# A cross-attention block and a recurrent block on one Trainium2 core: the last recurrence begun ahead of the second kept-back stage's mixes, and three sorts of stores moved to another queue

### Which function is being tuned?

```python
# block 0: cross-attention (16 heads of 32) and an MLP (512 -> 2048 -> 512)
h  = x + softmax(q(ln1(x)) k(ctx)^T / sqrt(32), masked) v(ctx) @ cproj + cproj_b
x0 = h + gelu(ln2(h) @ fc) @ proj                       # the block's output
# block 1: recurrent time mixing (32 heads of 16) and a channel-mixing FFN
xa = ln(x0);  sx = shifted(xa) - xa                     # shift along the positions
xxx = tanh((xa + sx*maa_x) @ maa_w1) -> 5 low-rank terms
xk, xw, xv, xr, xg = xa + sx * (maa_stack + xxx)
w = exp(-exp(time_decay + tanh(xw @ td_w1) @ td_w2))
r, k, v, g = xr@Wr.T, xk@Wk.T, xv@Wv.T, silu(xg@Wg.T)
# per head, state s of 16 x 16, over 112 positions:
#   out = r . (u*k v^T + s);   s = k v^T + w*s
x1 = x0 + (groupnorm(out) * gn_w + gn_b) * g @ Wo.T
xc = ln(x1);  sx2 = shifted(xc) - xc
kk = relu((xc + sx2*mix_k) @ Wfk.T)^2;  rr = sigmoid((xc + sx2*mix_r) @ Wfr.T)
result = x1 + rr * (kk @ Wfv.T)
```

### Which lines change?

Seven edits, in the order of the kernel:

1. The table `AHEAD`: the FFN products of k = 2 are made from step 12 on (before from step 14), its transposes at step 10 (before 13); one FR product instead of four FK products stands ahead of the sum of step 14, and seven products instead of eight are left after the last sum.
2. TensorE makes all four gate products of group 3 and then `last_cols(1)` (before: between the second and third of them); ScalarE likewise.
3. The additions of `last_add` go from GpSimd to VectorE (`last_out`).
4. The stores of keys, values and receptance go from GpSimd's queue to ScalarE's, in all groups: the store of block e-1 is issued behind the copy of block e. GpSimd keeps the stores of the decays and all loads.
5. ScalarE repeats the decays of steps 0 and 1 of group 3 ahead of the receptance copies (before: behind the third and fourth of them); in the other groups behind all four copies and stores.
6. In the last recurrence, from step 4 on, ScalarE and not VectorE copies the start state into S's first column, after the sum of step i-4.
7. `last_mixes(1)` goes from the end of `pre(3)` to ahead of step 4 of the last recurrence; `last_out`, `last_stats(2)` and `last_mixes(2)` stand one or two steps earlier.

```diff
-         10: [("fv", 1, 0), ("fv", 1, 1)], 11: [("fv", 1, 2), ("fv", 1, 3)],
-         13: [("ln", 2)], 14: [("fk", 2, at) for at in range(4)],
-         RS: [(kind, 2, at) for kind in ("fr", "fv") for at in range(4)]}
+         10: [("ln", 2), ("fv", 1, 0), ("fv", 1, 1)], 11: [("fv", 1, 2), ("fv", 1, 3)],
+         12: [("fk", 2, 0), ("fk", 2, 1)], 13: [("fk", 2, 2), ("fk", 2, 3)], 14: [("fr", 2, 0)],
+         RS: [("fr", 2, at) for at in range(1, 4)] + [("fv", 2, at) for at in range(4)]}
...
                     else:                                  # TensorE, pre(3)
-                        channels_out(names, w, mixed[4], any_bank, hi=2)
+                        channels_out(names, w, mixed[4], any_bank)
+                        piece_done(g, PRE_P[3])
                         last_cols(1)
-                        channels_out(names, w, mixed[4], any_bank, lo=2)
-                        piece_done(g, PRE_P[3])
...
-                        if i == 8:                         # GpSimd, last recurrence
-                            last_add(0)
+                        if i == 7:
                             last_store(0)
-                        elif i == 11:
+                        elif i == 9:
                             last_stds(2)
-                        elif i == 15:
-                            last_add(1)
+                        elif i == 13:
                             last_store(1)
...
-                for e in range(E):                         # GpSimd, and so for P 2 and P 3
-                    evacuated(pool, ("P", g, 1, e))
-                    store(g, 1, e)
...
+                if p == NG - 1 and i >= 4:                 # ScalarE, repeat_decays
+                    act.wait_ge(summed, i - 3)
+                    nc.scalar.activation(S_last[i % 4][:, :, 0], s0[:, i, :], ACT.Copy).then_inc(first_set, 1)
...
+            def store(g, j, e):
+                evacuated(act, ("P", g, j, e))
...
+                act.dma_start(dst.rearrange("b p t -> p b t"), HT[:, e, :].rearrange("p (b t) -> p b t", b=GB)
+                              ).then_inc(e_out[e], 16)
...
                 for j in (2, 3):                           # ScalarE, pre(g)
+                    if j == 3 and g == NG - 1:
+                        act.wait_ge(mix_ready, MIXES * (g + 1))
+                        repeat_decays(g, 0)
+                        repeat_decays(g, 1)
                     for e in range(E):
...
                         nc.scalar.activation(HT[:, e, :], tile(name)[:, 0:T], ACT.Copy).then_inc(freed(name), 1)
-                        if j == 3 and e >= 2:
+                        if e > 0:
+                            store(g, j, e - 1)
+                    store(g, j, E - 1)
+                    for e in range(E):
+                        if j == 3 and e >= 2 and g < NG - 1:
                             act.wait_ge(mix_ready, MIXES * (g + 1))
                             repeat_decays(g, e - 2)
...
-                    last_keys(2)                           # ScalarE, after the last step
-                    last_gate(2, 0, 2)
+                        elif i in (13, 14):
+                            last_keys(2, 2 * (i - 13), 2 * (i - 13) + 2)
+                    last_gate(2)
                     nc.scalar.activation(ahead[:, :], epsc[:, :], ACT.Sqrt)
                     group_std(p)
-                    last_gate(2, 2)
...
-                    own.step(nc.vector.tensor_copy(S[:, :, 0], s0[:, i, :]))
+                    if not last or i < 4:
+                        own.step(nc.vector.tensor_copy(S[:, :, 0], s0[:, i, :]))
...
-                    if k == NG - 1:                        # VectorE, last_out
-                        evacuated(dve, name)
-                        nc.vector.tensor_tensor(last_rows(k, b), last_rows(k, b), RR[b], ALU.add).then_inc(ffn_ready, 1)
+                    evacuated(dve, name)
+                    nc.vector.tensor_tensor(last_rows(k, b), last_rows(k, b), RR[b], ALU.add).then_inc(ffn_ready, 1)
...
-                if g == NG - 1:                            # VectorE, end of pre(3)
-                    last_mixes(1)
...
                     for i in range(RS):                    # VectorE, last recurrence
-                        if i in (7, 8):
-                            last_out(0, 2 * (i - 7), 2 * (i - 7) + 2)
-                        elif i == 11:
+                        if i == 4:
+                            last_mixes(1)
+                        elif i in (6, 7):
+                            last_out(0, 2 * (i - 6), 2 * (i - 6) + 2)
+                        elif i == 9:
                             last_stats(2)
                         elif i in (12, 13):
                             last_out(1, 2 * (i - 12), 2 * (i - 12) + 2)
-                        elif i == 14:
+                        if i == 12:
                             last_mixes(2)
```

More of the change, by code:

```diff
@@ L277, in build @@
         wrep_ready = sem("wrep_ready")
+        first_set = sem("first_set")
         scan_step = sem("scan_step")
@@ L977, in last_std @@
                                             -1.0, ALU.mult, ALU.mult).then_inc(shift_ready, 1)
[L979 to L982, removed]
             def last_store(k):
@@ L1096, in _ @@
                 for e in range(E):
-                    evacuated(pool, ("P", g, 1, e))
-                    store(g, 1, e)
-                for e in range(E):
                     pool.wait_ge(decay_ready, g * E + e + 1)
                     store(g, 2, e)
-                for e in range(E):
-                    evacuated(pool, ("P", g, 2, e))
-                    store(g, 3, e)
                 pool.wait_ge(w_out, 64 * (g + 1))
@@ L1111, in _ @@
                     last_std(1)
-                for e in range(E):
-                    evacuated(pool, ("P", g, 3, e))
-                    store(g, 0, e)
                 for e in range(E):
@@ L1316, in last_gate @@
                     nc.scalar.activation(RR[b], tile(name)[0:LQ, :], ACT.Sigmoid).then_inc(freed(name), 1)
+            def store(g, j, e):
+                evacuated(act, ("P", g, j, e))
+                if j == 2:
+                    dst = v_d[g * P:(g + 1) * P, :].rearrange("(b h) (j t) -> b (h j) t", b=GB, t=LQ)[
+                        :, e * P:(e + 1) * P, :]
+                else:
+                    dst = rkw_d[g * P:(g + 1) * P, :, :, :].rearrange("(b h) i s t -> b (h i) s t", b=GB)[
+                        :, e * P:(e + 1) * P, 1 if j == 1 else 0, :]
+                act.dma_start(dst.rearrange("b p t -> p b t"), HT[:, e, :].rearrange("p (b t) -> p b t", b=GB)
+                              ).then_inc(e_out[e], 16)
             def pre(g):
@@ L1329, in pre @@
                     nc.scalar.activation(HT[:, e, :], tile(name)[:, 0:T], ACT.Copy).then_inc(freed(name), 1)
+                    if e > 0:
+                        store(g, 1, e - 1)
+                store(g, 1, E - 1)
                 name = ("TD", g)
@@ L1360, in pre @@
                 for e in range(0 if g == NG - 2 else E - (g < NG - 1)):
-                    if g == NG - 1 and e == 2:
-                        last_cols(1)
                     name = ("P", g, 4, e)
@@ L1365, in pre @@
                     nc.scalar.activation(GT[:, e, :], tile(name)[:, 0:T], ACT.Silu).then_inc(freed(name), 1)
+                if g == NG - 1:
+                    last_cols(1)
             for e in range(E):
@@ L1399, in _ @@
                             last_gate(0, 2 * (i - 4), 2 * (i - 4) + 2)
[L1400 to L1404, removed]
+                        elif i in (8, 9):
+                            last_keys(1, 2 * (i - 8), 2 * (i - 8) + 2)
+                        elif i in (10, 11):
+                            last_gate(1, 2 * (i - 10), 2 * (i - 10) + 2)
+                        if i == 10:
                             last_norm(2)
-                        elif i == 13:
+                        elif i == 11:
                             last_cols(2)
-                    last_keys(2)
-                    last_gate(2, 0, 2)
+                        elif i in (13, 14):
+                            last_keys(2, 2 * (i - 13), 2 * (i - 13) + 2)
+                    last_gate(2)
                     nc.scalar.activation(ahead[:, :], epsc[:, :], ACT.Sqrt)
                     group_std(p)
-                    last_gate(2, 2)
                     for b in range(GB):
@@ L1511, in scan_unit @@
                     dve.wait_ge(wrep_ready, p * RS + i + 1)
+                    if last and i >= 4:
+                        dve.wait_ge(first_set, i - 3)
                     part = S[:, (stage - 1) * JH:stage * JH, :].rearrange("p j t -> p (j t)")
```

2 lines of the change are left out of this document (1 added, 1 removed).

### Where does the old version spend its time?

One profiled execution on the slowest core, in us unless ns is written; L12 is line 12 of the kernel. 1 busy time (PEld: TensorE's weight loads), 2 busy tenths in 40 slices (PEclk: granted clock), 3 DMA queues, 4 the chain that ended last, 5 costly groups with the idle time before them and its releaser, 6 DMA issues.

```text
span 1715.6 us, 21288 instructions
## 1 busy us (share of the span) xinstructions
PE 1617.9 (94%) x8000; PEld 869.7 (51%) x8000; DVE 1178.4 (69%) x1853; ACT 666.8 (39%) x1552; POOL 277.6 (16%) x369
## 2 busy tenths in 40 slices
PE   8999999899999999999999999999799997998978
PEld 4555555455555555555555545555455543444433
DVE  1232200567997995669988956699899765999841
ACT  2566311235664322256662232466442223213221
POOL 1000000132111001222110012221130122034020
PEclk9999999999999999999999999899999999999989
DMA  8020022052211224431122243510122334232131
GB/s 279 1 60 25 19 76 97 29 170 72 60 41 52 67 97 142 128 106 47 39 69 71 74 134 110 150 47 9 47 91 98 120 90 132 74 108 79 39 123 46
DMA packets 76884, 142.26 MB, mean 83 GB/s; under 512 B 16768, under 2 KB 26880, under 8 KB 76784
## 3 DMA queue, kind: packets, MB, share of 16 engines
q1 hardware_dynamic: 63104, 105.78, 19.1%
q0 software_dynamic: 11776, 31.70, 6.5%
q10 hardware_dynamic: 1904, 3.43, 0.6%
HBM read 117.03 MB, written 23.86 MB: 82 GB/s over the span
## 4 chain that ended last, share of the span: by engine, by line
PE 74%; DVE 17%; issue 4%; ACT 3%; DMA 1%; DVEq 0%; SPq 0%; POOL 0%; POOLq 0%; ACTq 0%
PE bank L347 41%; PE bank L729 8%; PE bank L567 8%; PE bank L389 4%; DVE C L1513 3%; PE bank L381 3%; PE bank L573 3%; PE bank L401 2%; DVE sm L1450 1%; DVE C L1505 1%; PE bank L695 1%; DVE C L1689 1%; DVE SX L1513 1%; PE bank L680 1%; DVE HT L1513 1%
## 5 line engine op out<-in xcount | busy, mean ns | idle before, releaser
L1513 DVE TENSOR_TENSOR_SCAN C<-XA,C 128x896 f32<-128x896 f32 x112 | 227.8, 2034 | 4.2 <-ACT XA L1183 1.0
L1450 DVE CUSTOM_DVE_ANT_0 sm<-bank,maskb 112x375 f32<-112x375 f32 x256 | 124.3, 542 | 138.3 <-PE bank L381 138.0
L347 PE MATMUL bank<-SX,ring 128*128 128x448 f32 (+2 forms) x568 | 198.5, 508 | 7.4 <-issue 3.7
L347 PE MATMUL bank<-ctx_t,Wk 128*128 128x375 f32 x512 | 196.9, 510 | 4.4 <-DMA ctx_t<-in_ctxT 4.4
L347 PE MATMUL bank<-Wv,ctx_t 128*125 128x512 f32 x384 | 180.9, 596 | 1.3 <-ACT C L1149 1.3
L389 PEld LDWEIGHTS bank<-ident,sm 112*125 112x125 f32 x768 | 123.9, 190 | 105.5 <-ACT sm L1164 44.1
L1170 ACT ACTIVATE probT<-bank 125x336 f32<-125x336 f32 x256 | 114.3, 447 | 160.1 <-PE bank L389 158.4
L1164 ACT ACTIVATE sm<-sm,nm 112x375 f32<-112x375 f32 x256 | 153.4, 600 | 2.7 <-DVE nm L1450 2.7
L347 PEld LDWEIGHTS bank<-SX,ring 128*128 128x128 f32 x568 | 104.1, 192 | 97.9 <-issue 92.0
L567 PE MATMUL bank<-HT,ring 128*128 128x448 f32 x384 | 146.3, 539 | 0.0
L389 PE MATMUL bank<-ident,sm 112*125 112x112 f32 x768 | 125.3, 272 | 8.9 <-ACT probT L1170 8.9
(11 more groups left out here) (192 smaller groups left out, 2396.0 us busy)
## 6 DMA issues: line engine op xcount, KB each, us to landing
ring<-in_stream SPq DMA_DIRECT2D x64, 1024.0 KB, 5.4
ctx_t<-in_ctxT SPq DMA_DIRECT2D x15, 750.0 KB, 4.9
rkw_scratch<-HT POOLq DMA_DIRECT2D x32, 224.0 KB, 5.5
rkw<-rkw_scratch POOLq DMA_DIRECT2D x24, 224.0 KB, 3.1
HT<-in_x SPq DMA_DIRECT2D x16, 224.0 KB, 5.4
X<-in_x SPq DMA_DIRECT2D x16, 224.0 KB, 6.0
rkw_scratch<-YB POOLq DMA_DIRECT2D x16, 224.0 KB, 3.1
v_scratch<-HT POOLq DMA_DIRECT2D x16, 224.0 KB, 5.6
```

What stands on the lines that cost most here:

```text
L347: last_ = nc.tensor.matmul(out_ap, pairs[k][0], pairs[k][1], start=(k == 0), stop=(k == len(pairs) - 1))
L1450: nc.vector.tensor_tensor_reduce(out=sm[0:LQ, slot, :], in0=tile(name)[0:LQ, 0:LK], in1=maskb[:, n % 2, :], scale=-SCALE, scalar=3.0e38, o ...
L1513: own.step(nc.vector.tensor_tensor_scan(out=part, data0=wrep[:, i % 2, :], data1=part, initial=0.0, op0=ALU.mult, op1=ALU.add))
```

### How long did it take before?

| | |
|---|---|
| median of three runs | 1714.9 us |
| profiled execution, its own time | 1717.74 us |
| its span, first to last instruction | 1715.6 us |
| TensorE busy | 1617.9 us (94%) |
| VectorE busy | 1178.4 us (69%) |
| ScalarE busy | 666.8 us (39%) |
| GpSimd busy | 277.6 us (16%) |
| mean granted TensorE clock | 0.976 of full speed |

### What was expected?

TensorE was taken to bound the kernel up to 1445 us, VectorE in the last recurrence. The gate's -18.7 us and +2.1 from earlier groups gave -16.6, off the median 1714.9: 1698.3 us, range 1694 to 1702.

### Did it help?

The kernel now needs 1.0% less time.

The changed kernel takes 1696.67 us, the median of four runs (1696.42 to 1701.45), where the kernel before took 1715.62 on the same chip. The ratio is 0.9895, 95% interval 0.9872 to 0.9918. In a second set of runs it took 1701.22 us where the kernel before took 1716.96: ratio 0.9900 (0.9875 to 0.9924). The forecast was 1698.3 us, a ratio of 0.9903.

A forecast was written before the change was run, and what follows sets the result against it.

The forecast's parts named there:

- Stores on ScalarE: Groups 0 to 2: store issues push the last value copy and delay product P 3, +0.7 us per group, +2.1 us.
- rival (c): Store issues block ScalarE and delay P 3 and group 3's receptance; at 2.5 us each, 1722 us; chance 0.05.
- Start: Start of the last recurrence: VectorE's idle wait at the border goes, about 1 us for receptance remains, -19.9 us.
- Additions: Last recurrence: eight additions on VectorE, each behind its product, 8 x 0.75 = +6.0 us.
- Column copies: Last recurrence: the first-column copy leaves VectorE in twelve steps, 12 x 0.20 = -2.4 us.
- Contention: Last recurrence: VectorE's scans, bonus products and column copies no longer slowed beside GpSimd's additions, -8.2 us.
- Waits for FV: Last recurrence: VectorE waits for TensorE's FFN value products, 1.5 us at step 6 and 0.7 at step 12, +2.2 us.
- Last sum: End of the last recurrence: its terms together, last step ending at 1591.6 instead of 1606.7 us, -15.1 us.
- Behind it: After the recurrence: root +0.7 us, y's store 4.1 not 8.7 us, FFN values bound the gate, which starts 18.7 us earlier.
- (a): After the recurrence: y's store stays slow and the gate waits for y, total -12.3 us, 1702.6 us; chance 0.16.
- (b): Last recurrence: late start from slow-landing stores (+4 us), or TensorE sets the pace (5 to 8 us), 1703 to 1708 us; chance 0.15.
- (d): Last recurrence's start doesn't move: something else holds it until about 1440 us, giving 1710.4 us; chance 0.06.

The follow-up runs named there:

- b1: Kernel before with only the stores of keys, values and receptance moved to ScalarE's queue: 1717.42 us, ratio 0.9999 to the kernel before.
- e4: Changed kernel with the stores of keys, values and receptance given back to GpSimd's queue: 1700.83 us, ratio 0.9903 to the kernel before.
- e1: Changed kernel with `last_mixes(1)` ahead of the last recurrence again, with the matching order of gates and columns: 1716.01 us, ratio 0.9989 to the kernel before.
- e3: Changed kernel with all 16 first-column copies of the last recurrence made by VectorE again: 1699.69 us, ratio 0.9901 to the kernel before.
- e2: Changed kernel with the additions of k = 0 to 2 given back to GpSimd: 1705.19 us, ratio 0.9926 to the kernel before.
- b3: Kernel before with only the additions of the kept-back stages' outputs moved from GpSimd to VectorE: 1715.22 us, ratio 0.9985 to the kernel before.
- e5: Changed kernel with the last output weights' load held until the last y is stored, so both are queued together: 1708.33 us, ratio 0.9944 to the kernel before.
- b2: Kernel before with y's store and column loads put ahead of the last output weights' load: 1718.66 us, ratio 1.0008 to the kernel before.

### Why was the prediction right?

- **Stores on ScalarE: +2.1 us forecast, 0 measured.** The one step that was wrong in kind: I let each issue take time from the copies. It lay beside them. The unchanged wait of P 3 shows it, and b1 (0.9999) agrees, though its interval alone would also allow 2.1 us. A sign of being wrong, issues over 1 us, did show: the median of the issues of keys and receptance is 0.45 us, but the longest 1.66. Two of them held ScalarE for 1.78 us behind the receptance copies, but no product of TensorE, so rival (c) falls by its place and not because an issue could hold nothing. The rule cited in the forecast, that another queue saves issue time alone (the Trainium skill, "DMA: Bandwidth & Descriptors", "Issuing engines are not separate DMA queues"), agrees in that no time was gained. The landing did move a little, to the worse: the value load is issued 0.8 and 1.3 us behind the border row in the two profiles of the changed kernel and 1.3 in b1, 0.15 before and 0.14 in e4.
- **Start: -19.9 forecast, -19.6 and -19.2 from border row to first product** in the two profiles. The agreement is in part luck. The forecast had the value load issued about when the border row starts and the first product 3 to 4 us behind that row, then 1 us of wait for the receptance. Measured, the load went out 0.8 to 1.3 us behind the row and the product started 5.3 to 5.8 us behind it, and the receptance was never waited for. e1 shows that the gain hangs on the start.
- **Mixes inside:** 7.25 us, forecast 7.2. **Additions:** product and addition take 1.33 us where a further product took 0.60, 8 x 0.73 = +5.8, forecast 6.0.
- **Column copies: -2.4 forecast, -1.1 by the steps of e3.** The term was mis-sized: of 0.20 us per copy with its gap, 0.11 was gap that the scan has behind the outer product anyway.
- **Contention: -8.2.** All scans take the 4.08 us a pair of the earlier trace rows and no copy over 0.2 us: the slow rows went with GpSimd's additions, and came back with them in e2. Summed over the recurrence, the kernel before has 3.9 us more of scans, 0.9 of bonus products and 3.3 of column copies than b3, together 8.1. b3 confirms the sum of this term and the additions (-2.6 against -2.2).
- **Waits for FV: +2.2 forecast**, none at step 6 and 0.79 at step 12, with the 0.38 for the decays 1.2 us. TensorE was ahead; its clock in this stretch was 0.99 and not 0.96, and no run shows how much that gave.
- **Last sum: -15.1 forecast, -14.6 and -14.5.** Too large a gain from the copies (by 1.3 us) and too large a cost of the waits (by 1.0) nearly cancel.
- **Behind it:** root +0.9 (forecast 0.7), y's store 3.6 us (forecast 4.1), the gate bound by the values as said: -18.1 and -17.7 against -18.7. e5 shows that y's store is long or short by what stands ahead of it, and the 3.6 us refute (a). Rivals (b) and (d) wanted a start 4 or 14 us later, or waits of 5 us and more for TensorE; the rows have neither.
- **Total:** behind the border -18.7 was forecast, and -17.9 and -16.8 us were measured from border row to end; ahead of it +2.1 was forecast, and 0 measured. The two errors are of opposite sign and cancel in part, so the whole, -16.6 forecast against -18.0 and -17.2 by the ratios, is nearer than its parts.
- **A slip:** the step that the forecast dates "1600.50 to 1510.48" began at 1500.60; its 9.9 us are right.

### What carries over to other kernels?

Where an in-order engine stands idle ahead of its long chain for the operands of a short side job, put the side job a few steps into the chain: it costs its own time there, and the wait goes. A transfer on the way out is worth what the other releaser of the same instruction leaves of it, so price it again after each edit that moves one of the two (here nothing, then 7 us). Before comparing single rows of two profiles, take a common row as zero.

### What did the runs show of the hardware?

- An issue of a store on ScalarE's queue took 0.37 us at the value copies (median 0.41, up to 1.66 for the other stores). The activation that started beside it ran its usual time; the one after that started only when the issue had ended: 0.10 us behind it in the changed kernel (383.96, 1.78 us of idle time) and in b1 (388.50, 0.53 us).
- Beside two of GpSimd's additions (112x512 float32) a pair of scans took 5.92 us and not 4.08, and the additions 6.50 us and not twice 1.26; the outer products kept their 2.00 us (e2).
- A store of 896 KB took 8.7 us to land when issued 0.4 or 1.1 us behind a weight load (e5, before), and 3.6 us when 5.4 us behind it or more (4.1 in b2, where the load came after it).
- The same stores came as other packets: by ScalarE's queue q10 has 25,344 packets more for 11.0 MB (434 bytes each), by GpSimd's queue q0 has 3,840 more for the same data (2.9 KB each). b1, with packets like the changed kernel's, took the same time as the kernel before. The median landing of a value store was 6.4 and 7.2 us in the two profiles of the changed kernel, 7.7 in b1, and 5.6 with GpSimd's queue, before and in e4.
- Two executions of one kernel whose granted clock between 50 and 100 us was 1.00 and 0.90 were 4.3 us apart at 200 us for the same work, and 5.1 us at the border.
